# Routing tokens to expert slots by per-tile scatters and gathers, with unread TensorE products in the first stage

### Which function is being tuned?

```python
# every block: x = layernorm(x + block(x))
x: self attention (1 head); x: cross attention to ctx (16 heads)
x, layer 0: scores = softmax(x @ gate_w.T)               # 64 experts
   idx = top_k(scores + gate_b, 6); weights = scores at idx
   # each expert takes its first CAP = 64 tokens in token order
   routed = sum over the 6 of weight * (silu(x w1) * (x w3)) w2   # I0 = 88
   x = layernorm(x + routed + shared_expert(x))
x, layer 1: self attention; cross attention;
   relative attention; 32 dense-computed experts with a top-4 gate
```

### What was edited?

VectorE now computes from the queue position the slot (expert times 64 plus position, or an out-of-range code) of each token's six picks, as integers in `dest`; the one-hot codes, the compact list and the index round trip are gone. In stage A GpSimd scatters every tile's rows six times, straight into `taken_rows` in slot order: 24 indirect DMAs a group, 16 of them issued after the group's own norms and 8 after the next group's first two norms, all 24 at the end for the last group. The SyncE queue loads the slots in eight plain DMAs once all 96 have landed. The experts' results go out in eight plain writes, and after the last of them GpSimd gathers 24 blocks a group into `yrows`; those of later groups are issued between norms of stage C. In stage A TensorE also runs 38 turns of two bf16 products of 128x512 (76 a group, two after each stream's turn) whose result nobody reads.

```diff
+        warm_b = sb("warm_b", [P, GW], BF16)
...
+        code = early([GT, E0])
+        over = early([GT, E0])
+        dest = sb("dest", [P, TILES, 8], U32)
         hz = early([STREAMS, 2 * SW])[0:I0]
-        comps = sb("comps", [P, 4 * 256])
+        xT2 = sb("xT2", [P, GW])
...
-        table = nc.dram_tensor("table", [P * TILES, row], F32, kind="Internal").ap()
-        ybuf = nc.dram_tensor("ybuf", [ROWS, D], F32, kind="Internal").ap()
-        slots = nc.dram_tensor("slots", [2, PAIRS, P], F32, kind="Internal").ap()
+        taken_rows = nc.dram_tensor("taken_rows", [SLOTS, row], F32, kind="Internal").ap()
+        made_rows = nc.dram_tensor("made_rows", [SLOTS + 1, D], F32, kind="Internal").ap()
...
-                reg = tiles(d, E0)[:, t, :]
+                reg = PS[:, a, (ST + t) * E0:(ST + t + 1) * E0]
...
-            once(pe, R0("hot_ready"), g, s)
-            once(pe, R0("part_ready"), g, s)
-            for q in range(E0 // QE):
-                for t in range(ST):
-                    first = (ST * s + t) * E0 + q * QE
-                    last = mm(PS[:, (a, d)[q // 2], (q % 2) * 256:(q % 2) * 256 + 256],
-                              oh1[:, first:first + QE, :].rearrange("p e c -> p (e c)"),
-                              rhs2[:, first:first + QE, :, :].rearrange("p e v c -> p (e v c)"), start=(t == 0), stop=(t == ST - 1))
-            last.then_inc(R0("comp_mm"), 1)
...
+        def pe_warm(turns):
+
+            for i in range(turns):
+                for bk in (6, 7):
+                    mm(bank(bk), ones_b[:], warm_b[:], start=True, stop=True)
+                yield
...
-                alternate(lambda s: pe_first(pe, g, s))
+                alternate(lambda s: pe_first(pe, g, s), pe_warm(WARM_TURNS))
...
-            pe.wait_ge(sem("slots_in"), 16)
-            for i in range(2):
-                last = nc.tensor.transpose(PS[:, 0, i * PAIRS:(i + 1) * PAIRS], idx_l[:, i, :], ident[0:PAIRS, 0:PAIRS])
-            last.then_inc(sem("idx_mm"), 1)
 
             def hidden(c):
 
-                pe.wait_ge(sem(f"gathered{c}"), 16 * 4)
+                pe.wait_ge(sem(f"rows_in{c}"), 16)
...
-            act(rhs2[:, te, 0, :], oh2[:, te, :], ACT.Copy, scale=co["part"]).then_inc(R0("part_ready"), 1)
...
-            d.wait_ge(sem("tab_out"), g * 16 + 16)
+            d.wait_ge(sem("tab_free"), g + 1)
...
-            yield from ch.step(V.scalar_tensor_tensor(c1[:, te], bank(bd)[:, 0:NE], 1.0, lg[:, tl, :].rearrange("p t e -> p (t e)"), ALU.add, ALU.mult))
-            yield from ch.step(V.tensor_scalar(pos[:, te], c1[:, te], 1.0, None, ALU.subtract))
+            V.tensor_scalar(over[:, tl, :], PS[:, ba, ST * E0:2 * ST * E0].rearrange("p (t e) -> p t e", t=ST), CAP - 0.5, float(2 * SLOTS), ALU.is_ge, ALU.mult)
+            yield from ch.step(V.tensor_tensor(code[:, tl, :], PS[:, ba, ST * E0:2 * ST * E0].rearrange("p (t e) -> p t e", t=ST), bcast(co["ebase"], 1, ST), ALU.add))
+            yield from ch.step(V.tensor_tensor(code[:, tl, :], code[:, tl, :], over[:, tl, :], ALU.add))
+            yield from ch.step(V.scalar_tensor_tensor(code[:, tl, :], code[:, tl, :], float(SLOTS + 1), lg[:, tl, :], ALU.min, ALU.mult))
+            for t in range(tl.start, tl.stop):
+                last = V.max(v8[:, t, :], code[:, t, :])
+            yield from ch.step(last)
+            V.tensor_scalar(dest[:, bass.ds(g * GT + ST * s, ST), :], v8[:, tl, :], 1.0, 0.0, ALU.subtract, ALU.max)\
+             .then_inc(R0("dest_ready"), 1)
...
-            yield from ch.step(V.tensor_scalar(c1[:, te], pos[:, te], 3.5, 0.125, ALU.subtract, ALU.mult))
-            yield from ch.step(V.tensor_scalar(c1[:, te], c1[:, te], MAGIC, MAGIC, ALU.add, ALU.subtract))
-            V.tensor_tensor(oh1[:, te, :], bcast(c1[:, te], 2, 8), bcast(co["low"], 1, NE), ALU.is_equal)
-            yield from ch.step(V.scalar_tensor_tensor(c2[:, te], c1[:, te], -8.0, pos[:, te], ALU.mult, ALU.add))
-            V.tensor_tensor(oh2[:, te, :], bcast(c2[:, te], 2, 8), bcast(co["low"], 1, NE), ALU.is_equal).then_inc(R0("low_ready"), 1)
-            yield "step"
-            once(d, R0("low_ready"), g, s)
-
-            d.wait_ge(R0("rank_ready"), g + 1)
-            for t in range(tl.start, tl.stop):
-                last = V.tensor_tensor(rhs2[:, t * E0:(t + 1) * E0, 1, :], oh2[:, t * E0:(t + 1) * E0, :],
-                                       bcast(scan[:, 0, t, 32:32 + E0], 2, 8), ALU.mult)
-            last.then_inc(R0("hot_ready"), 1)
-            yield
-            once(d, R0("comp_mm"), g, s)
-            for i, bk in enumerate((ba, bd)):
-                last = V.tensor_tensor(comps[:, i * 512:(i + 1) * 512], bank(bk), comps[:, i * 512:(i + 1) * 512], ALU.add)
-            ch(last)
...
-            d.wait_ge(sem("y_in"), g * 16 + 16)
+            d.wait_ge(sem(f"y_in{s}"), g * (16 * TOP0 * ST) + 16 * TOP0 * ST)
...
-            ch = Chain(d, "v_chain_m")
-            cv = comps[:].rearrange("p (q e w) -> p q e w", q=4, e=QE)
-            for q in range(4):
...
-            ch(V.tensor_copy(idx_f[:].rearrange("p i n -> p (i n)"), PS[:, 0, 0:2 * PAIRS]))
-            V.tensor_copy(idx_u[:], idx_f[:]).then_inc(sem("idx_ready"), 1)
...
+            zv = taken_rows.rearrange("(c p n) w -> c p (n w)", c=2, p=P)
+            for c in range(2):
+                sp.dma_start(zv[c], yrows[:].rearrange("p n d -> p (n d)")).then_inc(sem("zeroed"), 16)
+            sp.dma_start(made_rows[SLOTS:SLOTS + 1, :], yrows[0:1, 0, :]).then_inc(sem("zeroed"), 16)
...
-                sp.wait_ge(R0("tab_ready"), g * 2 + 2)
-                sp.dma_start(tab_v[:, bass.ds(g * GT, GT), :], tab[:]).then_inc(sem("tab_out"), 16)
...
-            sp.wait_ge(sem("pick_ready"), 1)
-            for i, w in ((0, 2), (1, 4)):
-                sp.dma_start(slots[i].rearrange("n s -> (n s)").rearrange("(q p c) -> p q c", q=4, c=8),
-                             idxw[:, w, :].rearrange("p (q c) -> p q c", q=4)).then_inc(sem("slots_out"), 16)
-            sp.wait_ge(sem("slots_out"), 16 * 2)
-            sp.dma_start(idx_l[:], slots.rearrange("i n s -> n i s")).then_inc(sem("slots_in"), 16)
+            rows_v = taken_rows.rearrange("(n p) w -> p n w", p=P)
+            made_v = made_rows[0:SLOTS, :].rearrange("(n p) d -> p n d", p=P)
+            sp.wait_ge(sem("scattered"), 16 * TOP0 * TILES)
+            for c in range(8):
+                sp.dma_start(xb[:, 4 * c:4 * c + 4, :], rows_v[:, 4 * c:4 * c + 4, :]).then_inc(sem(f"rows_in{c}"), 16)
...
+                sp.wait_ge(sem("yb_ready"), 4 * c + 4)
+                sp.dma_start(made_v[:, 4 * c:4 * c + 4, :], yb[:, 4 * c:4 * c + 4, :]).then_inc(sem("made"), 16)
...
-            sp.wait_ge(sem("scattered"), 16 * PAIRS)
-            yv = ybuf.rearrange("(p n) d -> p n d", p=P)
...
-                sp.dma_start(yrows[:], yv[:, bass.ds(g * GT * TOP0, GT * TOP0), :]).then_inc(sem("y_in"), 16)
...
-                ch = Chain(pool, "p_chain")
-                need_apart(pool, R0("mask_ready"), g * 2 + 2)
-                for i in range(6):
-                    w = 1 << i
-                    a_, b_ = scan[:, i % 2], scan[:, 1 - i % 2]
-                    ch(G.tensor_tensor(b_[:, :, 32:32 + E0], a_[:, :, 32:32 + E0], a_[:, :, 32 - w:32 + E0 - w], ALU.add))
-                ch(G.tensor_tensor(scan[:, 0, :, 32:32 + E0], scan[:, 0, :, 32:32 + E0], bcast(vb[:], 2, E0), ALU.add))
-                G.tensor_scalar(vb[:], vb[:], float(GT * TOP0), None, ALU.add).then_inc(R0("rank_ready"), 1)
-                pool.wait_ge(R0("rank_ready"), g + 1)
-            pool.wait_ge(sem("idx_ready"), 1)
-            pool.wait_ge(sem("tab_out"), 16 * GROUPS + 16)
-            for n in range(PAIRS):
-                nc.gpsimd.indirect_dma_start(xb[:, n, :], None, table, bass.IndirectOffsetOnAxis(idx_u[:, 0, n:n + 1], 0))\
-                  .then_inc(sem(f"gathered{n // 4}"), 16)
-            pool.wait_ge(sem("zeroed"), 16 * GROUPS)
-            for n in range(PAIRS):
-                pool.wait_ge(sem("yb_ready"), n + 1)
-                nc.gpsimd.indirect_dma_start(ybuf, bass.IndirectOffsetOnAxis(idx_u[:, 1, n:n + 1], 0), yb[:, n, :], None,
-                                             bounds_check=ROWS - 1, oob_is_err=False).then_inc(sem("scattered"), 16)
...
+            def scatter(g, first, last):
+                for i in range(first, last):
+                    s, t, k = i // (ST * TOP0), i // TOP0, i % TOP0
+                    if i == first or i % (ST * TOP0) == 0:
+                        pool.wait_ge(R0("dest_ready"), STREAMS * g + s + 1)
+                    G.indirect_dma_start(taken_rows, bass.IndirectOffsetOnAxis(dest[:, GT * g + t, k:k + 1], 0), tab[:, t, :], None,
+                                         bounds_check=SLOTS - 1, oob_is_err=False).then_inc(sem("scattered"), 16)
+
+            def gather(g, s):
+                if g:
+                    pool.wait_ge(sem("y_used"), STREAMS * (g - 1) + s + 1)
```

(126 more changed lines are left out.)

### What does the profiler show before the change?

How to read it: one execution, slowest core, us unless ns; L and a number is a source line. 1 busy time by engine, 2 the same in 40 slices (tenths; PEclk the granted TensorE clock), 3 DMA queues, 4 the chain that set the end, 5 groups by cost and what they waited for, 6 DMA issues and landing times.

```text
span 1151.0 us, 15947 instructions
## 1 busy us (share of the span) xinstructions
PE 793.7 (69%) x5452; PEld 563.9 (49%) x5452; DVE 667.5 (58%) x1906; ACT 384.5 (33%) x730; POOL 129.0 (11%) x164
## 2 busy tenths in 40 slices
PE   3856856757519743756678697578697678697796
PEld 2544544535308642533456554355454455454574
DVE  5466486475721005557656658656658656658665
ACT  2514324234202211543125263125363125353232
POOL 0020020110227640000000000000000000000000
PEclk8677668667655555776589899589899589899698
DMA  5012021120058851017000035000025000023000
GB/s 175 1 32 73 0 54 51 32 73 0 14 126 121 161 197 39 2 68 224 1 1 1 1 113 180 11 1 1 1 100 193 11 1 1 1 91 128 10 1 10
DMA packets 36571, 66.13 MB, mean 57 GB/s; under 512 B 21353, under 2 KB 26513, under 8 KB 35099
## 3 DMA queue, kind: packets, MB, share of 16 engines
q1 hardware_dynamic: 31835, 60.81, 16.1%
q0 software_dynamic: 2560, 3.43, 3.1%
q10 hardware_dynamic: 2112, 1.05, 0.3%
HBM read 39.40 MB, written 27.69 MB: 58 GB/s over the span
## 4 chain that ended last, share of the span: by engine, by line
issue 65%; PE 17%; DVE 8%; POOL 4%; DMA 3%; ACT 2%; SPq 0%; POOLq 0%; DVEq 0%; ACTq 0%
PE PS L594 3%; PE PS L548 3%; PE PS L554 2%; POOL rstd L1274 2%; PE PS L607 1%; PE PS L483 1%; POOL late L1286 1%; PE PS L328 1%; DVE mx L937 1%; DVE work L935 1%; DVE work L938 1%; PE PS L431 1%; PE PS L416 1%; PE PS L425 1%; DMA slots<-idxw 1%
## 5 line engine op out<-in xcount | busy, mean ns | idle before, releaser
L1084 DVE SCALAR_TENSOR_TENSOR acc<-PS,gate,acc 128x128 f32<-128x128 f32 x512 | 143.9, 344 | 128.7 <-PE PS L554 128.6
L554 PEld LDWEIGHTS PS<-late,land 128*128 128x128 f32 x1024 | 145.4, 208 | 104.7 <-issue 104.2
L554 PE MATMUL PS<-late,land 128*128 128x128 f32 x1024 | 149.1, 293 | 30.2 <-DVE acc L1084 30.2
L548 PE MATMUL PS<-comps,late 128*128 128x512 f32 x256 | 152.8, 683 | 19.9 <-ACT land L735 13.6
L1274 POOL TENSOR_TENSOR rstd<-ve,half 128x2 f32<-128x2 f32 x64 | 43.7, 702 | 908.5 <-DVE ve L837 908.5
L735 ACT ACTIVATE land<-PS 128x512 f32<-128x512 f32 x128 | 76.9, 601 | 129.4 <-PE PS L548 129.0
L669 ACT ACTIVATE work<-work 128x1024 f32<-128x1024 f32 x48 | 51.0, 1063 | 144.3 <-DVE work L938 144.0
L425 PE MATMUL PS<-cst,work 128*128 128x128 f32 x384 | 68.8, 338 | 42.1 <-ACT work L669 42.1
L425 PEld LDWEIGHTS PS<-cst,work 128*128 128x128 f32 x384 | 55.2, 174 | 56.2 <-ACT work L669 55.7
L431 PEld LDWEIGHTS PS<-vexp,work 128*64 128x64 f32 x1536 | 63.2, 174 | 27.3 <-issue 24.4
L328 PE MATMUL PS<-cst,x 128*128 128x128 f32 x64 | 20.2, 420 | 79.9 <-DVE x L843 79.8
(11 more groups left out here) (191 smaller groups left out, 1248.2 us busy)
## 6 DMA issues: line engine op xcount, KB each, us to landing
relbuf<-big SPq DMA_DIRECT2D x16, 1016.0 KB, 5.0
work<-in_w SPq DMA_DIRECT2D x24, 352.0 KB, 9.7
big<-relbuf SPq DMA_DIRECT2D x32, 256.0 KB, 4.0
ybuf<-yrows SPq DMA_DIRECT2D x4, 1536.0 KB, 7.6
yrows<-ybuf SPq DMA_DIRECT2D x4, 1536.0 KB, 8.0
ctx<-in_ctxT SPq DMA_DIRECT2D x16, 256.0 KB, 6.2
late<-in_keys SPq DMA_DIRECT2D x1, 2048.0 KB, 10.3
late<-in_values SPq DMA_DIRECT2D x1, 2048.0 KB, 15.0
```

Source lines behind the costliest of these rows:

```text
L548: mm(bank(hidden[e % n]), keys[:, e, :], xT2, start=True, stop=True).then_inc(F1("he_mm"), 1)
L554: last = mm(PS[:, output[(e - 1) % n], t * D:(t + 1) * D], he[:, (e - 1) % 2, t * P:(t + 1) * P], values[:, e - 1, :], start=True, stop=True)
L1084: last = V.scalar_tensor_tensor(acc[:, t, :], PS[:, output[(e - 1) % n], t * D:(t + 1) * D], gate[:, t, e - 1:e], acc[:, t, :], ALU.mult, ...
```

### How long did it take before?

| what | value |
|---|---|
| time, median of 3 (lowest to highest) | 1150.97 us (1149.08 to 1153.8) |
| profiled execution: its own time, its span | 1152.87 us, 1151.0 us |
| mean granted TensorE clock | 0.757 |
| busy in the span: PE, DVE, ACT, POOL | 793.7, 667.5, 384.5, 129.0 us |
| 30 to 110 us (stage A): PE busy, DVE busy, clock | 54.88, 49.58 of 80.00 us, 0.71 |
| first transpose of the experts starts | 341.98 us |
| 350 to 420 us (experts): PE busy, clock | 56.31 of 70.00 us, 0.50 |
| indirect scatter, median from issue to landing | 6.0 us |
| loads of keys and values (2 MB each), the same | 10.3 and 15.0 us |

### What did the forecast say?

Stage A was taken to be bound by a dependence chain through DVE and PE, its last part routing arithmetic. The terms summed as -27 + 21 - 20 + 5 - 5 + 21 = -5 us, giving 1146 us, range 1115 to 1178.

### What happened to the run time?

Slower: a run takes 2.4% more time than it did.

The changed kernel takes 1177.78 us (median of 4, 1176.14 to 1180.89) against 1150.66 us: the ratio is 1.0235, with a 95% interval of 1.0203 to 1.0268. It is 27 us slower.

A forecast was written before the change was run, and what follows sets the result against it.

The forecast's parts named there:

- The way to a slower kernel that was named: Stage A: the clock is not lifted, the unread products cost 48 us in all, and the time is about 1214 us.
- The gathers: Start of stage C: a write, 24 gathers at 1.25 us (30 us) and a landing make the second sum end 21 us later.
- Later gathers hide between norms: Stage C: gathers after those of the first group are issued between norms and add no time.
- The wait of the norm behind 16 scatters: Stage A: the next group's first norm waits about 7 us on GpSimd in three groups, giving 21 us back.
- The saving in the routing arithmetic: End of each stage A group: 14.4 us fall to 5 us, so three groups save 9 us each, 27 us.
- The clock: Stage A: unread products lift TensorE's clock from 0.69 to near 1.0, net 5 us a group, 20 us.
- The engine side: Stage A on TensorE: the lifted clock shortens real products by 16 us a group; the 76 unread ones cost 18 us.
- the share on the path: Stage A: some 10 of 16 us shortening and a third of the unread products' 18 us count, net 5 us a group.
- The way into the experts: After the last group: 24 scatters (30 us), landing (6 us) and slot loads start the experts 5 us later after the last position.
- The experts themselves: Experts: their eight chunks lose one wait for weights, gaining 5 us.

### Why was the prediction wrong?

The forecast was 1146 us, a gain of 5 us; the kernel took 1177.78 us, a loss of 27 us and the very end of the stated range of 1115 to 1178 us. The way to a slower kernel that was named, a clock that is not lifted, did not happen. The main cause of the loss is the way the expert results come back: 24 indirect gathers for the first group of stage C now stand between the last expert result and the first sum. From the copy of the last result to the end of the second sum 51.0 us pass (404.22 to 455.21), where it was 20.3 us. With those gathers alone replaced by two plain loads of the same size the kernel took 1144.38 us, 33 us less, and was faster than before (ratio 0.9896, 0.9853 to 0.994).

- **The gathers, predicted to make the second sum 21 us later; measured 30.7 us.** The place and the kind were right, the size was not, and this is the step that failed worst. It priced them by GpSimd's issue, 1.25 us each and 30 us in all, which is what the issue took, plus an ordinary landing. But most picks are beyond the experts' capacity (the scatters wrote about 600 rows of 12288 picks), and the change lets all of them read one zero row. The DMA engines fell behind: the last gather was awaited 16.9 us after its issue, with a DMA share of 0.86 at 47 GB/s. With those picks spread over thousands of rows the share was 0.17 at 48 GB/s, the median landing fell from 6.7 to 2.5 us, the sum ended 37.2 us after the last result, 17 us later than before the change, and the kernel took 1161.45 us. So without the one row the price of 21 us would have been high enough; what it had at nothing is the time of that row in the DMA engines, 13.8 us here.
- **"Later gathers hide between norms" failed for the first group.** The stretch to the norm after its relative attention grew from 115.2 to 119.7 us. With the picks spread it was 115.6 us, so the same row is behind it; that it was in the way of the relative attention's own DMAs is read from the waits. The Trainium skill says in "DMA: Bandwidth & Descriptors" (Queues, rings and completion order) that each DMA engine goes round its queues packet by packet; the trace agrees as far as it goes, since the write of the relative scores that ended waits of 3 us on ScalarE before ended one of 7.5 us after, and one of 3.4 us with the picks spread.
- **The wait of the norm behind 16 scatters, predicted 7 us in each of three groups; measured 8.7 us** (VectorE idle 9.34 us where it was idle 0.69 us). Right in kind. With 8 scatters there instead of 16 the wait vanished, stage A's last norm came 22.7 us earlier and the median was 1155.0 us.
- **The saving in the routing arithmetic, predicted 9 us a group; measured 11 us** (14.4 to 3.2 us in the last group).
- **The clock, predicted to go near 1.0 and to bring 20 us; it went from 0.69 to 0.94 and brings 8 to 13 us.** Without the unread products the kernel took 1190.92 us. The engine side was right: in 80 us of stage A TensorE's own products took some 21 us less than without the unread ones, which themselves took 24 us. The step that failed is the share on the path: a net 5 us a group were put there, and a group became only 2 to 3 us shorter (72 against 74 to 75 us). Which waits of stage A hide the rest is not shown.
- **The way into the experts, predicted 5 us longer from the last use of the position; it is the same** (303.7 to 341.98 us before, 295.4 to 333.06 us after). The 24 scatters and the load of the slots replace a chain of equal length. The experts themselves gained 6.5 us where 5 were expected; TensorE's idle time of 6.86 us at 391 us is gone.
- **Left out: the start.** The zeroing of the slot buffer, 3 MB, is now queued ahead of the first tokens. TensorE waited 7.42 us for them, and the first norm came 5.9 us later. No run takes the zeroing out, so this cause is read from the order of the queue.

Against the forecast the gathers, the norm's wait, the start and the relative attention came out dearer by 10, 5, 6 and 4 us, and the clock brought 7 to 12 us less. The routing arithmetic, the way into the experts and the experts came out some 13 us better together, so by luck the miss is smaller than these errors.

### What carries over to other kernels?

An indirect gather has two prices, the issue on GpSimd and the time of its rows in the DMA engines, and data with many dropped entries can make the second the larger one: give dropped entries different rows (16 us here), or don't fetch them. Before a reduction or exchange moves from plain loads to gathers, look at the place where its first use is awaited; hiding the later ones does not help the first. Work put on an engine that looks idle also delays the small instructions queued behind it: see how long the engine has until the next one is asked for (here 12 us, and 16 scatters take 20).

### What did the runs show of the hardware?

- Gathers of 128 rows of 512 bytes, most of them from one row of HBM, kept the DMA engines at a share of 0.86 at 47 GB/s; with the repeated row spread over thousands it was 0.17 at 48 GB/s. Over the whole kernel the same 7680 packets and 6.76 MB took 10.8% of the engines' time and 2.3%.
- Scatters whose indices are nearly all out of bounds cost GpSimd 0.97 us each plus 0.30 us between them, no less than a gather's 0.94 us, but hardly any DMA time: from 30 to 270 us, where most of them are issued, the share was 0.04 to 0.09 with all other loads, and their median landing was 2.1 us.
- The same sequence of expert products ran at clock 0.50 for 71 us in one kernel, with PE busy 93% of the time in the middle, and at 1.00 for most of 48 us in an execution of another that differs only in the order of scatters. Both began it at 0.50, after some 35 us without a product. The second kernel's ten executions were of two kinds, 1129.35 and 1135.1 us or 1152.13 to 1158.71 us.
